# A four-layer graph network on one core: the last scatter in edge order, issued in the stage of the node layers, and the node base beside two edge stages

## The chip, the cores and the metric

One core of one Trainium2 chip runs the kernel. The metric is the device time of one execution in microseconds (us). TensorE, VectorE, ScalarE and GpSimd stand as PE, DVE, ACT and POOL in the profile, SyncE as SP; "SPq" and "POOLq" are the queues of instructions that only issue transfers.

## The reference, cut to what matters

There are 100,000 nodes with 16 features and 50,000 edges, sorted by their target `dst`. Four layers follow each other, each added to its input:

```python
edge_index = jnp.stack([src, dst])
h = relu(layernorm(x));  x = x + L0(h, edge_attr_16, src, dst)      # attention over the edges of a node, summed at dst
h = relu(layernorm(x));  x = x + L1(h, src, dst, edge_weight)       # messages summed at src, and a cubic of x itself
h = relu(layernorm(x));  x = x + L2(h, edge_attr_8, edge_index)     # x @ root_w + root_b, and a message per edge, added at dst
h = relu(layernorm(x));  x = x + L3(h, edge_index)                  # three graph convolutions (16 to 32 to 64 to 128), three dense layers
return x
# one graph convolution: out[n] = relu(dinv[n] * (sum over edges into n of dinv[src] * (y @ W)[src] + ...) + b)
```

A node needs four sums over the edges that end at it: of layer 2 (16 wide) and of the three convolutions (16, 32 and 64 wide), 128 numbers in all. The rest of what a node needs, its row after layers 0 and 1 and the linear part of layer 2 together with the factor dinv, is called the node base.

## The kernel before, in words

The program is a row of stages with a barrier of all engines after each. `setup` builds masks and indices, `features` the first layer norm, `attention` layer 0, `message_sum` layer 1. Then four edge stages compute for every edge the running sums over the edges with the same target: `edge_layer` (el), `gcn_first` (gf), and `gcn_next` twice (tiles g_, first with width 16, then with width 32). `node_base` and `node_gcn` (tiles ng_) end the program.

The edges are padded to 50,176 and lie on 128 partitions with 392 each. The edge stages walk them in 28 chunks, and each chunk has 14 columns. Loops run in passes of two chunks (k = 0 and 1), written once for the first pass and then as a hardware loop. For each chunk POOL issues 14 indirect transfers, which fetch 128 rows each, so 392 in a stage; the indices of a chunk are put in place by SP (el) or by ACT (gf, g_), and a row buffer has two halves, so POOL gathers chunk c+2 when DVE has used chunk c. SP stores the running sums of each chunk into a table in HBM (`t2`, `t3a`, `t3b`, `t3c`; the profile writes `t2` as t_rows).

In `edge_layer` SP goes through each pass in order: the indices of chunk c (L1004), once the gather two chunks earlier is done; the edge attributes `ea` (L1006), once PE is two chunks behind; the store of the sums of chunk c-2 (L134).

`node_base` does two things side by side. The final scatter (fs_): for each of 28 edge chunks SP loads the four tables' rows into `fs_rows` (L1380), 14 rows of 128 numbers on each partition, and POOL writes them with 14 indirect transfers to `final_nodes` (L1393), where only the last edge of a run of equal targets has a valid index (`end_b`), so that one row in HBM holds the node's four sums. The node base (nb_): DVE, ACT and PE work through 784 columns of 128 nodes in 28 chunks of 28 columns, with three layer-norm roots by ACT and one product by PE each.

`node_gcn` walks 56 chunks of 14 columns. SP loads the chunk's rows of `final_nodes` into one of four buffers `ng_f` (L1570); DVE, PE and ACT run the convolutions' and dense layers' steps as a software pipeline with lags up to 4 chunks, and SP stores the result with a lag of 6 (L1574). DVE's first operation on a chunk is L1794. Edges in a chunk of the final scatter are spread over all 128 blocks of the node order, so in this kernel the scatter must have ended before the first node chunk is loaded.

Of the kernel before, what the change touches and what calls it, by code (L numbers as in the profile page):

```python
# [23 lines left out]
P = 128  # L24
# [237 lines left out]
def setup(core, io, d, lanes, m):  # L262
# [32 lines left out]
    with ctx, nc.Block() as block:  # L295
# [36 lines left out]
        def _(v):  # L332
# [16 lines left out]
            st.did(nc.vector.scalar_tensor_tensor(m["end_b"][:], m["ends_not"][:], float(FAR), at_b[:], ALU.mult, ALU.add))  # L349
# [618 lines left out]
def edge_layer(core, io, d, m, lanes, base):  # L968
# [26 lines left out]
    with ctx, nc.Block() as block:  # L995
        @block.sync
        def _(sp):
            sp.dma_start(edge_w[:], io["edge_w"]).then_inc(consts, DMA)
            sp.dma_start(root_w[:], io["root_w"]).then_inc(consts, DMA)
            for i, _ in passes(sp, LOOP):  # L1000
                for k in range(2):
                    a = i * (2 * G) + k * G
                    sp.wait_ge(got[k], i * (G * DMA))
                    sp.dma_start(idx[:, k, :], io["src_b"][:, cols(a, G)]).then_inc(idx_in[k], DMA)  # L1004
                    sp.wait_ge(w_in, (2 * i + k) * NW)
                    sp.dma_start(ea[:, k], io["ea_t"][:, cols(a, G), :]).then_inc(ea_in[k], DMA)  # L1006
                    if not isinstance(i, int):
                        runs.store(sp, d["t2"], 2 * i + k - 2, k)
# [111 lines left out]
def gcn_first(core, io, d, m, lanes, base, qf, dinv, y0):  # L1120
# [4 lines left out]
    runs = Runs(core, sb, "gf_", D, m["run_mask"])  # L1125
    idx, rows = sb("gf_idx", [P, 2, G], I32), sb("gf_rows", [P, 2, G, D])
# [9 lines left out]
    with ctx, nc.Block() as block:  # L1136
        @block.sync
        def _(sp):
            store_runs(sp, d["t3a"], runs)
# [22 lines left out]
        def _(pe):  # L1162
            lanes.tensor(pe, D, True, p_lane, lanes_ready, lanes_turned)

        @block.vector
        def _(v):
            tt = nc.vector.tensor_tensor
            runs.clear(v)
            v.sem_inc(used, 2)
            st = Steps(v, own, STEPS_GF)  # L1170
            for i, _ in passes(v, LOOP):
                st.start_pass(i)
                for k in range(2):
# [12 lines left out]
                    runs.scan(v, adds, c, k)  # L1186
                st.end_pass()
# [4 lines left out]
def store_runs(sp, table, runs):  # L1192

    for i, _ in passes(sp, EC // 2):
        for k in range(2):
# [34 lines left out]
def gcn_next(core, io, d, m, lanes, W, weights, bias, table, sums_d, y, y_out, qf, dinv):  # L1230
# [17 lines left out]
    runs = Runs(core, sb, n_, W2, m["run_mask"])  # L1248
    carry_in, carried = sem(n_ + "carry_in"), sem(n_ + "carried")
# [4 lines left out]
    with ctx, nc.Block() as block:  # L1254
        @block.sync
        def _(sp):
            sp.dma_start(wt[:], weights).then_inc(consts, DMA)
            sp.dma_start(bs[:], bias).then_inc(consts, DMA)
            store_runs(sp, sums_d, runs)
# [663 lines left out]
```

## Time and profile before

| what | us |
|---|---|
| median of three runs (6639.3 to 6655.64) | 6642.95 |
| the profiled execution: its own time | 6650.8 |
| the profiled execution: span from first to last instruction | 6648.9 |
| PE busy in it | 2876.9 (43%) |
| DVE busy | 3957.5 (60%) |
| ACT busy | 1391.3 (21%) |
| POOL busy | 4355.0 (65%) |

The profiled execution took 1.9 us more than its span. The 40 slices of the page show that POOL is busy at six to eight tenths from 2% to 90% of the span and not at all in the last tenth, that PE is at nine tenths only in the last tenth, and that the granted clock of PE is nine tenths or more all the way. An engine's share over the whole span says little here, since each stage has its own limit; the stages are to be read one by one.

### The profile page before, as it was taken

The numbers are of one execution on the slowest core, as the hardware profiler recorded it, in microseconds if no ns is written. First come the engines' busy times: TensorE is split into PE (matmuls) and PEld (weight loads), VectorE is DVE, ScalarE is ACT, GpSimd is POOL, SyncE is SP. The second block draws the span as 40 slices with busy tenths as digits, with TensorE's granted clock in tenths as the row PEclk, the third lists the DMA queues.
The fourth block names the chain that finished last, engine by engine and source line by source line (L and its number), as shares of the span: only waits on it lengthen the run. The fifth ranks groups of instructions, "written<-read, shape, count | busy, mean of one in ns | idle before, by whom it ended". The sixth has DMA issues, their size and how long they took to land. (4 is left out here: it accounts for less than half of the span.)

```text
span 6648.9 us, 56470 instructions
## 1 busy us (share of the span) xinstructions
PE 2876.9 (43%) x11892; PEld 1762.1 (27%) x11892; DVE 3957.5 (60%) x7146; ACT 1391.3 (21%) x3042; POOL 4355.0 (65%) x3928
## 2 busy tenths in 40 slices
PE   0766776666621111110477500022245521129998
PEld 0444444444421111110255300011122211114444
DVE  7888888888875555555376522211122246657886
ACT  1443343333310000000000000001111110005555
POOL 0777777777768888887677577677667757750000
PEclk9999999999999999999999999999999999999999
DMA  5222222222222222222100011112122245532221
GB/s 222 50 54 50 51 54 51 51 50 54 50 56 34 34 33 34 26 34 26 11 15 16 12 13 13 13 18 19 20 30 37 37 87 124 126 108 85 87 87 60
DMA packets 626545, 337.20 MB, mean 51 GB/s; under 512 B 491577, under 2 KB 587283, under 8 KB 625864
## 3 DMA queue, kind: packets, MB, share of 16 engines
q1 hardware_dynamic: 402530, 257.58, 13.3%
q0 software_dynamic: 169920, 55.88, 10.0%
q10 hardware_dynamic: 54054, 23.29, 1.2%
q8 instruction: 14, 0.23, 0.0%
q14 instruction: 27, 0.22, 0.0%
HBM read 190.10 MB, written 152.56 MB: 52 GB/s over the span
## 5 line engine op out<-in xcount | busy, mean ns | idle before, releaser
L614 PE MATMUL p_w<-att_ef,att_w 17*128 17x512 f32 x784 | 704.2, 1074 | 387.8 <-DMA att_ef<-in_ef_t 236.2
L828 POOL DMA_INDIRECT l_nodes<-ms_total,ms_to x392 | 616.3, 1572 | 134.4 <-issue 122.4
L561 POOL DMA_INDIRECT att_xsr<-x_and_h,att_xsi x392 | 431.9, 1102 | 265.8 <-DMA att_xsi<-in_src_s 147.0
L579 POOL DMA_INDIRECT att_nodes<-att_rows,att_end x392 | 494.3, 1261 | 127.1 <-issue 125.4
L570 POOL DMA_INDIRECT att_xdr<-in_x,att_xdi x392 | 474.9, 1212 | 119.5 <-issue 119.5
L859 PE MATMUL p_ms<-one_only,ms_same_before 128*128 128x49 bf16 x392 | 85.7, 219 | 1070.6 <-DVE ms_same_before L948 1070.6
L1316 DVE TENSOR_TENSOR g_a<-g_rows,y 128x224 f32<-128x224 f32 (+1 forms) x56 | 40.6, 725 | 791.6 <-DMA g_rows<-t3a_rows,g_idx 412.4
L1393 POOL DMA_INDIRECT final_nodes<-fs_rows,fs_idx x392 | 403.8, 1030 | 140.7 <-issue 123.4
L1213 POOL DMA_INDIRECT g_rows<-t3b_rows,g_idx x392 | 401.2, 1023 | 136.2 <-issue 125.7
L813 POOL DMA_INDIRECT ms_a<-att_nodes,ms_idx x392 | 396.6, 1012 | 138.4 <-issue 104.5
L1020 POOL DMA_INDIRECT el_rows<-l_nodes,el_idx x392 | 375.9, 959 | 165.5 <-issue 121.7
L1213 POOL DMA_INDIRECT gf_rows<-t_rows,gf_idx x392 | 377.2, 962 | 134.1 <-issue 125.1
L1213 POOL DMA_INDIRECT g_rows<-t3a_rows,g_idx x392 | 376.3, 960 | 134.2 <-issue 124.3
L614 PEld LDWEIGHTS p_w<-att_ef,att_w 17*128 17x128 f32 x784 | 243.1, 325 | 707.2 <-DVE att_mxv L726 353.6
L1057 PE MATMUL p_el_w<-el_edge_w,el_ea 9*128 9x256 f32 x784 | 354.5, 640 | 135.5 <-DVE el_prod L1099 135.5
L623 PEld LDWEIGHTS p_att_out<-att_sel,att_ratio 128*128 128x128 f32 x1568 | 346.4, 333 | 15.5 <-issue 11.8
L623 PE MATMUL p_att_out<-att_sel,att_ratio 128*128 128x16 f32 x1568 | 336.7, 365 | 15.4 <-DVE att_ratio L707 15.4
L859 PEld LDWEIGHTS p_ms<-one_only,ms_same_before 128*128 128x128 bf16 x392 | 46.0, 117 | 1078.0 <-DVE ms_same_before L948 1078.0
L1295 PE MATMUL g_p_turn<-ident,g_agg 128*128 128x128 f32 (+2 forms) x168 | 50.1, 436 | 635.7 <-DVE g_agg L1318 635.7
L1057 PEld LDWEIGHTS p_el_w<-el_edge_w,el_ea 9*128 9x128 f32 x784 | 251.0, 328 | 228.4 <-DVE el_prod L1099 154.9
L647 ACT COPY att_hs<-att_xsr 128x256 f32<-128x256 f32 x392 | 129.3, 400 | 859.0 <-DMA att_xsr<-x_and_h,att_xsi 858.2
L605 PE MATMUL p_hb<-ident,att_hs 128*128 128x128 f32 x784 | 192.9, 427 | 258.7 <-ACT att_hs L647 258.7
(303 smaller groups left out, 7897.2 us busy)
## 6 DMA issues: line engine op xcount, KB each, us to landing
final_nodes<-att_zeros SPq DMA_DIRECT2D x98, 512.0 KB, 2.7
ng_f<-final_nodes SPq DMA_DIRECT2D x56, 896.0 KB, 4.3
ms_srow<-in_src_rows SPq DMA_DIRECT2D x28, 896.0 KB
x_and_h<-ft_row ACTq DMA_DIRECT2D x14, 896.0 KB, 3.6
att_pen<-pen_row SPq DMA_DIRECT2D x98, 128.0 KB, 3.3
t3c_rows<-g_row SPq DMA_DIRECT2D x28, 448.0 KB, 3.1
fs_rows<-t3c_rows SPq DMA_DIRECT2D x28, 448.0 KB
nb_a<-att_nodes SPq DMA_DIRECT2D x28, 252.0 KB
```

The costliest lines, as they stand in the source:

```text
L561: nc.gpsimd.indirect_dma_start(out=xs_rows[:, k, t, :], out_offset=None, in_=d["xh"][:, :], in_offset=bass.IndirectOffsetOnAxis(ap=xs_idx[ ...
L570: nc.gpsimd.indirect_dma_start(out=xd_rows[:, k, t, :], out_offset=None, in_=io["x"][:, :], in_offset=bass.IndirectOffsetOnAxis(ap=xd_idx[ ...
L579: nc.gpsimd.indirect_dma_start(out=d["a0"][:, :], out_offset=bass.IndirectOffsetOnAxis(ap=end_idx[:, k, t:t + 1], axis=0), in_=rows[:, k, ...
L605: mm = nc.tensor.transpose(p_hb[u][:, t * P:(t + 1) * P], hs[:, k, t, u * P:(u + 1) * P], m["ident"][:])
L614: mm = nc.tensor.matmul(p_w[u][:, q, :], weights[:, (2 * q + u) * P:(2 * q + u + 1) * P], ef[:, k, :], start=True, stop=True)
L623: mm = nc.tensor.matmul(p_out[:, t, :], ratio[:, u, t * P:(t + 1) * P], sel[:], start=(u == 0), stop=(u == 1))
L813: nc.gpsimd.indirect_dma_start(out=a0r[:, k, t, :], out_offset=None, in_=d["a0"][:, :], in_offset=bass.IndirectOffsetOnAxis(ap=idx[:, k, t ...
L828: nc.gpsimd.indirect_dma_start(out=d["a1"][:, :], out_offset=bass.IndirectOffsetOnAxis(ap=to_idx[:, g, t:t + 1], axis=0), in_=total[:, g, ...
L1020: nc.gpsimd.indirect_dma_start(out=rows[:, k, t, :], out_offset=None, in_=d["a1"][:, :], in_offset=bass.IndirectOffsetOnAxis(ap=idx[:, k, ...
L1057: mm = nc.tensor.matmul(p_w[(k * NW + q) % 3][:, j * D * D:(j + 1) * D * D], ea[:, k, 2 * q + j, :], edge_w[:], start=True, stop=True)
L1213: nc.gpsimd.indirect_dma_start(out=rows[:, k, t, :], out_offset=None, in_=table[:, :], in_offset=bass.IndirectOffsetOnAxis(ap=idx[:, k, t: ...
L1393: nc.gpsimd.indirect_dma_start(out=d["f"][:, :], out_offset=bass.IndirectOffsetOnAxis(ap=idx[:, k, t:t + 1], axis=0), in_=rows[:, k, t, :] ...
```

## The change

There are four parts.

1. In the final stage, `node_gcn`, POOL now does the final scatter while the node layers run. The edge chunks are now 1,792 neighbours in the sorted order (14 on each partition), so the scatter advances through the nodes in order, and the node order is changed in the same way: a node chunk is 1,792 neighbours. POOL issues the loads of the four tables itself, three chunks ahead, into four buffers. A counter `landed` goes up by one per edge chunk. Before SP loads a node chunk, it loads from SBUF the number of edge chunks which that node chunk needs (`need`) and waits for `landed` to reach it. With these inputs the numbers are 1, 2, 2, 3, 3, 3, 4, ... 27, 27, 28, 28, 28: for node chunk c about c/2 + 1, and the last three need all 28.
2. The stage `node_base` is gone. Its node part is now the class `NodeBase`, one chunk of 28 columns in each pass of `gcn_first` (14 chunks) and of the first `gcn_next` (14 chunks), with one buffer of each kind in place of two.
3. `gcn_first` loads two index rows more and two short tables, and DVE computes the scatter indices (`end_f`) and `need` at its start; `end_b` is no longer computed in `setup`.
4. In `edge_layer` SP loads the indices of a chunk one step earlier, before it waits for PE.

```diff
@@ edge_layer, sync
-            for i, _ in passes(sp, LOOP):
+            def source_idx(i, k):
+                since(sp, got[k], i * (G * DMA))
+                sp.dma_start(idx[:, k, :], io["src_b"][:, cols(i * (2 * G) + k * G, G)]).then_inc(idx_in[k], DMA)
+
+            source_idx(0, 0)
+            for i, last in passes(sp, LOOP, last_apart=True):
                 for k in range(2):
-                    a = i * (2 * G) + k * G
-                    sp.wait_ge(got[k], i * (G * DMA))
-                    sp.dma_start(idx[:, k, :], io["src_b"][:, cols(a, G)]).then_inc(idx_in[k], DMA)
+                    if not (last and k):
+                        source_idx(i + k, 1 - k)
                     sp.wait_ge(w_in, (2 * i + k) * NW)
@@ gcn_first (in gcn_next the same two calls stand in the k == 0 and k == 1 halves of DVE's pass)
+            node.begin(sp)
+            for dst, src in ((at_f, "dst_f"), (next_f, "next_f"), (chunk_from, "dst_from"), (upto, "upto")):
+                sp.dma_start(dst[:], io[src]).then_inc(ends_loaded, DMA)
@@ scalar
+                    if k == 0:
+                        node.scalar(act, i)
@@ vector
                     runs.scan(v, adds, c, k)
+                    if k == 0:
+                        node.vector(v, node_st, i)
+                    else:
+                        node.finish(v, i)
@@ gcn_next, tensor
                     mm.then_inc(out_in, 1)
+                    if node and k == 0:
+                        node.tensor(pe, i, m["ident"][:])
@@ gcn_next, vector
                 aggregate(i, 1, 2 * i + 1)
                 finish(i, 0, 2 * i)
+                if node:
+                    node.vector(v, node_st, i)
                 if not last:
                     aggregate(i + 1, 0, 2 * i + 2)
                 finish(i, 1, 2 * i + 1)
+                if node:
+                    node.finish(v, i)
@@ class NodeBase (vector: the operations of node_base's pass; scalar and tensor as there)
+    def load(self, sp, i):
+        since(sp, self.used, i)
+        at = cols((self.first + i) * 2, 2)
+        for dst, src in ((self.x, self.io["x"]), (self.a0, self.d["a0"]), (self.a1, self.d["a1"])):
+            rows = src[0:NP, :].rearrange("(c p j) w -> p c j w", p=P, j=G)
+            sp.dma_start(dst[:].rearrange("p (c j) w -> p c j w", j=G), rows[:, at, :, :]).then_inc(self.rows_in, DMA)
+    def scalar(self, act, i):
+        if is_first(i):
+            act.wait_ge(self.ones_in, 1)
+        for r in range(3):
+            act.wait_ge(self.var_in, 3 * i + r + 1)
+            self.nc.scalar.activation(self.root[:, r], self.var[:, r], ACT.Sqrt).then_inc(self.root_in, 1)
+        act.wait_ge(self.turn_in, i + 1)
+        self.nc.scalar.copy(self.turned[0:TG * D], self.p_turn[:]).then_inc(self.turned_in, 1)
@@ store_runs
+        if node:
+            node.load(sp, i)
@@ node_gcn, sync
                     sp.wait_ge(used, c + 1)
+                    edge_chunks = sp.value_load(m["need"][0:1, c:c + 1], min_val=1, max_val=EC)
+                    sp.wait_ge(landed, edge_chunks)
+                    sp.dma_start(f[:, c % 4], f_rows[:, c]).then_inc(f_in[c % 4], DMA)
@@ node_gcn, gpsimd (new)
+            def load_rows(e):
+                for src, a, w in parts:
+                    pool.dma_start(rows[:, e % NB, :, a:a + w], src[:, e]).then_inc(row_in[e % NB], DMA)
+
+            def scattered(e):
+                pool.wait_ge(sent[e % NB], (e // NB + 1) * (G * DMA))
+                pool.sem_inc(landed, 1)
+
+            for e in range(NB - 1):
+                load_rows(e)
+            for e in range(EC):
+                pool.wait_ge(row_in[e % NB], (e // NB + 1) * (4 * DMA))
+                for t in range(G):
+                    nc.gpsimd.indirect_dma_start(
+                        out=d["f"][:, :], out_offset=bass.IndirectOffsetOnAxis(ap=m["end_f"][:, e * G + t:e * G + t + 1], axis=0),
+                        in_=rows[:, e % NB, t, :], in_offset=None, bounds_check=NP - 1, oob_is_err=False).then_inc(sent[e % NB], DMA)
+                if e:
+                    scattered(e - 1)
+                if e + NB - 1 < EC:
+                    load_rows(e + NB - 1)
+            scattered(EC - 1)
```

How the instructions move shows best in three places. The first is SP in the loop of `edge_layer`, of before; ISA and REGISTER_ALU rows compute a semaphore's value or wait (the semaphores bear the names of their first use, so these are not to be read):

```order
L1004 DMA el_idx<-in_src_b 128x14
L1005 ISA
L1006 ISA [waits att_hb_out]
L1006 DMA el_ea<-in_ea_t 9x1792
L132 REGISTER_ALU
L134 ISA [waits tables_filled]
L134 DMA t_rows<-el_row 128x224
L1004 ISA [waits cnt_back]
L1004 DMA el_idx<-in_src_b 128x14
```

and of the change:

```order
L1001 DMA el_idx<-in_src_b 128x14
L1008 ISA
L1009 ISA [waits att_hb_out]
L1009 DMA el_ea<-in_ea_t 9x1792
L132 REGISTER_ALU
L134 ISA [waits tables_filled]
L134 DMA t_rows<-el_row 128x224
L83 ISA
L1001 ISA [waits rows_out]
L1001 DMA el_idx<-in_src_b 128x14
```

The two read alike, but the wait ahead of each el_idx is now for the other half (cnt_back, then rows_out), and the indices that it loads are those of the next chunk and not of this one.

The second place is ACT in the loop of the first `gcn_next`; g_idx are the gather's indices of the next pass, g_nb_root and g_nb_turned belong to the node base. Before:

```order
L1275 COPY g_turned<-g_p_turn 112x256
L83 ISA
L1221 ISA
L1221 COPY g_idx<-qf 128x14
L83 ISA
L122 ISA
L122 COPY g_mask<-run_mask 128x480
L126 ISA
L83 ISA
L128 COPY g_row<-g_sums 128x32x14
L1272 REGISTER_ALU
L1275 COPY g_turned<-g_p_turn 112x256
```

and of the change, from the end of the first half of a pass to the second half's indices:

```order
L128 COPY g_row<-g_sums 128x32x14
L1433 ISA
L1434 ACTIVATE g_nb_root<-g_nb_var 128x28
L1433 REGISTER_ALU
L1434 ACTIVATE g_nb_root<-g_nb_var 128x28
L1433 REGISTER_ALU
L1434 ACTIVATE g_nb_root<-g_nb_var 128x28
L1436 COPY g_nb_turned<-g_nb_p_turn 112x512
L1317 REGISTER_ALU
L1320 COPY g_turned<-g_p_turn 112x256
L1262 ISA
L1262 COPY g_idx<-qf 128x14
```

Four operations of the node base, each behind a wait, now stand between the two halves, and the second half's g_idx stands behind them. On PE the node base's transposes and products stand at the same place.

The third place is POOL in the final scatter. Before, a loop over passes in `node_base`, with the loads on SP:

```order
L1390 ISA
L1393 DMA final_nodes<-fs_rows,fs_idx 100352x128 x14
L1389 REGISTER_ALU
L1393 DMA final_nodes<-fs_rows,fs_idx 100352x128 x14
L68 REGISTER_ALU
```

and of the change, the end of the stage of the node layers:

```order
L1601 DMA fs_rows<-t_rows 128x14x16
L1601 DMA fs_rows<-t3a_rows 128x14x16
L1601 DMA fs_rows<-t3b_rows 128x14x32
L1601 DMA fs_rows<-t3c_rows 128x14x64
L1612 DMA final_nodes<-fs_rows,end_f 100352x128 x14
L1601 DMA fs_rows<-t_rows 128x14x16
L1601 DMA fs_rows<-t3a_rows 128x14x16
L1601 DMA fs_rows<-t3b_rows 128x14x32
L1601 DMA fs_rows<-t3c_rows 128x14x64
L1612 DMA final_nodes<-fs_rows,end_f 100352x128 x42
```

Four direct transfers now stand in POOL's own stream behind each 14 scatters (112 in all, 12 of them ahead of the first scatter), and the last three edge chunks have none behind them.

## Rows read from the trace of the kernel before

**Rows 1.** Windows: length, busy PE, PEld, DVE, ACT, POOL, clock, DMA share, GB/s.
```profile
3775.00:4300.00 525.00, 0.67 (x2) 0.27 (x2) 117.51 (x313) 33.01 (x112) 378.78 (x393) 1.00 0.18 12
5394.08:5938.20 544.12, 88.21 (x336) 69.16 (x336) 320.57 (x645) 36.68 (x140) 403.79 (x392) 1.00 0.51 121
5938.20:6648.90 710.70, 629.27 (x3472) 336.64 (x3472) 541.30 (x1347) 383.71 (x784) 0.00 (x0) 1.00 0.24 82
```

**Rows 2.** What POOL's gathers of edge_layer waited for: us in total, times.
```profile
  DVE el_x L1079: 25.7, 11
  DMA el_idx<-in_src_b: 18.0, 3
```

**Rows 3.** Edge_layer, start us and duration; in brackets idle before and releaser.
```profile
3214.71 1.02 POOL L1020 DMA_INDIRECT el_rows<-l_nodes,el_idx  x1 [15.08 <-DMA el_idx<-in_src_b]
...
3437.22 0.34 SPq L1004 DMA_DIRECT2D el_idx<-in_src_b  x1
...
3439.81 0.94 POOL L1020 DMA_INDIRECT el_rows<-l_nodes,el_idx  x1 [2.42 <-DVE el_x L1079]
```

**Rows 4.** Gathers and DVE in gcn_first, two chunks.
```profile
4017.20 0.39 DVE L1176 TENSOR_TENSOR gf_x<-base,gf_rows 128x224 f32<-128x224 f32 x1 [12.60 <-DMA gf_rows<-t_rows,gf_idx]
...
4021.51 0.66 DVE L116 TENSOR_TENSOR_SCAN gf_sums<-gf_mask,y 128x240 f32<-128x240 f32 x1
...
4034.92 0.39 DVE L1176 TENSOR_TENSOR gf_x<-base,gf_rows 128x224 f32<-128x224 f32 x1 [12.75 <-DMA gf_rows<-t_rows,gf_idx]
```

**Rows 5.** First gcn_next: one chunk, then the last gather and the last chunk.
```profile
4505.99 0.54 DVE L1316 TENSOR_TENSOR g_a<-g_rows,y 128x224 f32<-128x224 f32 x1 [14.03 <-DMA g_rows<-t3a_rows,g_idx]
...
4508.11 0.21 ACT L1221 CAST g_idx<-qf 128x14 int32 x1
...
4508.27 1.16 DVE L116 TENSOR_TENSOR_SCAN g_sums<-g_mask,y 128x480 f32<-128x480 f32 x1
...
4511.46 1.12 PE L1301 MATMUL g_p_out<-g_w,g_turned 112*128 112x224 f32 x2
...
4807.60 0.94 POOL L1213 DMA_INDIRECT g_rows<-t3a_rows,g_idx  x1 [0.30 <-issue]
4810.24 0.54 DVE L1316 TENSOR_TENSOR g_a<-g_rows,y 128x224 f32<-128x224 f32 x1 [13.90 <-DMA g_rows<-t3a_rows,g_idx]
```

**Rows 6.** The first chunk of the node base.
```profile
5405.64 0.62 DVE L1452 TENSOR_TENSOR nb_x<-nb_x,nb_a 128x448 f32<-128x448 f32 x1 [10.35 <-DMA nb_a<-l_nodes]
...
5416.69 0.62 DVE L1476 SCALAR_TENSOR_TENSOR nb_h<-nb_xc,nb_rs 128x448 f32<-128x448 f32 x1
...
5418.57 0.59 ACT L1415 COPY nb_turned<-nb_p_turn 112x512 f32<-112x512 f32 x1 [2.27 <-PE nb_p_turn L1427]
...
5419.21 2.05 PE L1431 MATMUL nb_p_lin<-nb_root_w,nb_turned 113*128 113x112 f32 x8 [0.68 <-ACT nb_turned L1415]
```

**Rows 7.** POOL's transfers by line: busy, mean ns, then idle before, releaser.
```profile
L828 POOL DMA_INDIRECT l_nodes<-ms_total,ms_to x392 | 616.3, 1572 | 134.4 <-issue 122.4
...
L579 POOL DMA_INDIRECT att_nodes<-att_rows,att_end x392 | 494.3, 1261 | 127.1 <-issue 125.4
...
L1393 POOL DMA_INDIRECT final_nodes<-fs_rows,fs_idx x392 | 403.8, 1030 | 140.7 <-issue 123.4
```

**Rows 8.** SP's issues in node_base: ns min/median/max.
```profile
L1380 SPq DMA_DIRECT2D fs_rows<-t3b_rows x28: 804/900/1129, 5398.0 to 5897.4; - x28
...
L1383 SPq DMA_DIRECT2D nb_a<-att_nodes x28: 345/345/434, 5401.2 to 5900.9; - x28
```

**Rows 9.** The last stage: first load, first chunk, third last and last chunk.
```profile
5946.79 22.75 SPq L1570 DMA_DIRECT2D ng_f<-final_nodes  x5
...
5951.31 0.39 DVE L1794 TENSOR_TENSOR node_base<-node_base,ng_f 128x224 f32<-128x224 f32 x1 [11.46 <-DMA ng_f<-final_nodes]
...
6582.85 0.39 DVE L1794 TENSOR_TENSOR node_base<-node_base,ng_f 128x224 f32 x1
...
6606.65 0.39 DVE L1794 TENSOR_TENSOR node_base<-node_base,ng_f 128x224 f32 x1
```

More of the change, by code:

```diff
@@ L1162, in _ @@
         def _(pe):
+            for i, _ in passes(pe, LOOP):
+                node.tensor(pe, i, m["ident"][:])
             lanes.tensor(pe, D, True, p_lane, lanes_ready, lanes_turned)
@@ L1168, in _, with final_rows @@
             runs.clear(v)
+            node.clear()
             v.sem_inc(used, 2)
             st = Steps(v, own, STEPS_GF)
+            node_st = Steps(v, node_own, STEPS_NB)
+            def final_rows():
+                e = Steps(v, ends_own)
+                v.wait_ge(ends_loaded, 4 * DMA)
+                e.did(tt(not_end[:], at_f[:], next_f[:], ALU.is_equal))
+                over_chunks = chunk_from[:].rearrange("p (o e) -> p o e", o=1).to_broadcast([1, NC, EC])
+                e.did(tt(below[:], over_chunks, over(upto[:], EC), ALU.is_lt))
+                e.wait()
+                e.did(nc.vector.scalar_tensor_tensor(m["end_f"][:], not_end[:], float(FAR), at_f[:], ALU.mult, ALU.add))
+                e.did(nc.vector.tensor_reduce(covered[:], below[:], AX.X, ALU.add))
+                e.wait()
+                e.did(nc.vector.tensor_scalar(m["need"][:], covered[:], 1.0, None, ALU.max))
+                e.wait()
             for i, _ in passes(v, LOOP):
+                if is_first(i):
+                    final_rows()
                 st.start_pass(i)
@@ L1303, in _ @@
                     mm.then_inc(out_in, 1)
+                    if node and k == 0:
+                        node.tensor(pe, i, m["ident"][:])
             lanes.tensor(pe, W2, True, p_lane, lanes_ready, lanes_turned)
@@ L1335, in _ @@
                 finish(i, 0, 2 * i)
+                if node:
+                    node.vector(v, node_st, i)
                 if not last:
@@ L1556, in node_gcn @@
     tu0_in, tu1_in, tu2_in, h3_in, h4_in, h5_in = (sem(f"ng_{n}") for n in ("tu0_in", "tu1_in", "tu2_in", "h3_in", "h4_in", "h5_in"))
+    NB = 4
+    rows, row_in, sent, landed = sb("fs_rows", [P, NB, G, FW]), [sem(f"fs_row_in{k}") for k in range(NB)], [sem(f"fs_sent{k}") for k in range(NB)], sem("fs_landed")
+    parts, start = [], 0
+    for name in ("t2", "t3a", "t3b", "t3c"):
+        w = d[name].shape[1]
+        parts.append((d[name][1:EP + 1, :].rearrange("(e p j) w -> p e j w", p=P, j=G), start, w))
+        start += w
     loads = [(w1, "w1b"), (w2, "w2b"), (w3, "w3"), (b3, "b3"), (wl1, "wl1"), (bl1, "bl1"), (wl2, "wl2"), (bl2, "bl2"), (wl3, "wl3"), (bl3, "bl3")]
-    f_rows, out_rows = d["f"].rearrange("(p t) w -> p t w", p=P), out.rearrange("(p t) w -> p t w", p=P)
+    f_rows, out_rows = d["f"].rearrange("(c p j) w -> p c j w", p=P, j=G), out.rearrange("(c p j) w -> p c j w", p=P, j=G)
     tiles = lambda c: cols(c * G, G)
```

283 lines of the change are left out of this document (118 added, 165 removed).

## The prediction

> **What bounds the kernel now.** I read the table of slices on the page first: POOL is busy from 2% to 90% of the span, PE is nearly full only behind that. A table of windows over the stages then shows each stage's limit. In `gcn_first` POOL is busy for 378.8 of 525 us and DVE for 117.5; in `node_base` POOL for 403.8 of 544.1 and DVE for 320.6; in `node_gcn` PE for 629.3 of 710.7 and POOL not at all [rows 1]. POOL's 0.3 us between two transfers, which the page calls issue (123.4 us over 391 in the final scatter), comes on top, so 392 transfers fill such a stage: 403.8 + 123.4 = 527 of 544 [rows 1, 7]. The granted clock is 1.00 in all these windows, the higher level of 2.4 GHz, and is no term. So `node_base` and `node_gcn` stand one behind the other with different engines full, and the edge stages leave DVE idle. That is what the change can win. The timelines of the stages then give the single terms; for the last one the question is what POOL pays for loads that it issues itself.
>
> **Removed: the stage `node_base`.** From its first instruction to that of the next stage it takes 5938.20 - 5394.08 = 544.1 us, barrier included [rows 1]. Its work goes elsewhere, below.
>
> **`edge_layer`, indices one step earlier.** POOL waits 13 times for named releasers, 25.7 + 18.0 us in all [rows 2]. One of them, 15.1 us, is the stage's start and stays [rows 3]. The name "el_x" is misleading: SP issues el_idx at 3437.22, POOL starts 2.59 us later at 3439.81 [rows 3], and that DVE operation's semaphore only came last among those that the profile shows. The indices' load is what is late. One chunk earlier it lands before the gather ahead of it has ended. The other 28.6 us go down to 0.3 us each, over 12 waits: -25.0. What is late next is POOL's own issue. If the named DVE operation is the true releaser, this is 0.
>
> **Node base in `gcn_first`.** A chunk of the node base takes DVE from 5405.64 to 5417.31, 11.7 us [rows 6]. A pass of two edge chunks lasts 2 x 17.7 = 35.4 us, set by POOL, and DVE needs 5.0 us per edge chunk [rows 4]. The sum 10 + 11.7 + 0.6 (the last addition) is 22 of 35.4. The order is what matters: SP loads the node rows behind the store of the chunk before, which I put at 4 us into the pass (this chunk's scan ends at 5.0), three issues take up to 0.9 us each [rows 8], and a load lands about 4.5 us after its issue [rows 9], so DVE starts near 10 and ends at 22. The second edge chunk, due at 17.7, waits until 22, its index copy is done near 24.5, and POOL wants that at 34. It is hidden. At the end nothing hides it: the last edge chunk starts 4 us late, and the addition follows: +4.5.
>
> **Node base in the first `gcn_next`.** Here ACT's second index copy stands behind the node base (the second of the places shown above). Let g_a of a pass's second chunk start at 0. The scan ends at 3.4 [rows 5], the node base's h at 15.1, its product on PE ends 3.95 us later at 19.1 [rows 6], since PE's and ACT's second half also stand behind it. From agg to the index copy's end is 2.33 - 1.1 = 1.2 us [rows 5], so the indices are there at 20.3. POOL wants them earlier: its last transfer of a chunk starts 2.64 us before g_a [rows 5], the next gather so 1.4 before it, and ends 17.7 us later at 16.3. It waits 4.0 us in each of 13 passes: +52. At the end, the last chunk's products end at 19.1 + 5.5 in place of 6.6 [rows 5], +18.0, and +0.7 for the addition: +18.7.
>
> **POOL beside more DVE work.** A transfer takes 1030 ns on the average beside the node base [rows 7] and 378.78 / 393 = 964 ns in `gcn_first` [rows 1]. Part of it may be the scatter's own. All of it gives 0.066 x 14 x 28 = +26, the other bound is 0; I take the upper one. DVE's index work at the start of `gcn_first`, five operations, lies beside the first gather of 17.7 us: 0.
>
> **The last stage: scatter and node layers together.** Two node chunks take 2 x (6606.65 - 5951.31) / 55 = 23.8 us [rows 9]. An edge chunk costs POOL 14 x (1.03 + 0.31) = 18.8 us [rows 7] and four loads. Each of these 112 loads has 1,792 separate pieces in SBUF (128 partitions, 14 rows). Before, SP issued them, and no direct transfer from POOL stands in the trace. From below, a load costs what a scatter of 128 rows costs, 1.03 us. From above, in proportion to the pieces, 14 x 1.03 = 14.4 us. The nearest row for the same transfer is SP's own issue: 900 ns for the 1,792 pieces of t3b, 345 for a transfer of 128 pieces, 2.6 times as much [rows 8]. Applied to POOL, 2.6 x 1.03 = 2.7, with the gap L = 3.0 us. I take that. Then an edge chunk takes 18.8 + 12.0 = 30.8 us, more than 23.8, and POOL sets the pace.
>
> The end: the last three node chunks need all 28 edge chunks. POOL's whole stream is 28 x 18.8 + 112 L = 527 + 336. The scatter's landing takes about 2.6 us (as a gather's [rows 5]), the load of the node chunk 4.5, and from the third last chunk to the end it is 6648.90 - 6582.85 = 66.1 [rows 1, 9]. The stage takes 600 + 112 L = 936 us, against 710.7: +225. SP's load of a number and its wait come on its own queue, behind them the stores of results six chunks back; these were due long before and have two buffers: 0.
>
> The Trainium skill, "SBUF — State Buffer", section "Who interferes with whom", says that GpSimd cannot write descriptors while VectorE works in a mode with two ports. The trace has something like it: the scatter of `attention`, where DVE is busiest, takes 1261 ns in place of 1030 [rows 7]. At that price an edge chunk costs 14 x (1.26 + 0.32) = 22.2 us, and the last stage 95 us more. I keep 18.8, measured beside the same buffers.
>
> **The sum**, against the profiled execution's 6650.8: -544.1 - 25.0 + 4.5 + 52 + 18.7 + 26 + 225 = -243, which gives 6408. The profiled execution is 7.9 us above the median of the runs, so 6400 as a median.
>
> **Rivals.**
> - *The pieces cost nothing.* L = 1.3, an edge chunk takes 24.0 us, as long as two node chunks, and only the start is late. The second node chunk needs two edge chunks, of which the counter tells only behind the third: 12 L + 18.8 + 2 x 24.0 + 4.5 = 87 us into the stage, against 5951.31 + 11.9 - 5938.20 = 25. So +62 in place of +225: 6237. For it: SP issues all the pieces in 0.9 us [rows 8]. Against it: POOL computes in software what SP does not, 1.03 us for 128 rows. The Trainium skill, "DMA: Bandwidth & Descriptors", section on the anatomy of one DMA on the SWDGE path, is on its side: one can emit a lot of descriptors before the added cost shows.
> - *The pieces are paid one by one, and it is slower.* The place is POOL's queue in the last stage. The scatter with an addition, which also has to read its 128 targets, takes 1572 ns, 0.54 more than one without [rows 7]. If that is the price of 128 pieces, a load costs 1.03 + 13 x 0.54 = 8.1 us and L = 8.4; the stage takes 600 + 941 = 1541 us, +830 in place of +225: 7005. It decides from L = 5.2 on, a load of 4.9 us, where 600 + 112 L - 711 eats the 468 that the rest gains. Against it: the addition may cost for other reasons, and regular addresses should be cheaper than indexed ones. In full proportion it would be 7710.
> - *The node base isn't hidden.* If in both edge stages POOL waits for the whole of a node chunk, 16.5 us in 27 passes, that is +445 in place of 52: near 6795. Against it: 22 of 35.4 us, and two buffers of rows.
> - *The overlap isn't there* (each node chunk waits as for the whole scatter). The numbers of the wait (1, 2, 2, 3 ... 28) exclude it.
>
> **Chances.** POOL's loads between 1.3 and 4.9 us: 0.50. Free loads: 0.13. Paid by pieces, over 4.9 us: 0.34. Node base not hidden: 0.03. The likeliest case has 6400 and its own range is 6240 to 6640. The whole range reaches from free loads, 6235, to 8.1 us each, 7005; what lies above (some 0.14) and below (0.03) is left out. A measurement of this kernel tells 0.3% from no change. Faster: 0.13 and nearly all of 0.50, 0.62; within 0.3% 0.02; slower 0.36.
>
> **What would show it.** In the changed kernel's profile: no stage between the last `gcn_next` and the node layers; el_idx gone from POOL's waits in `edge_layer`; no wait of POOL in `gcn_first` beyond 0.3 us, and one of 4 us per pass ahead of a g_idx gather in the first `gcn_next`; POOL's direct transfers in the last stage, whose mean is the number that decides; POOL busy to near the end there and SP's node loads released by it, the last at some 66 us from the end. A mean of 1 us, or one over 4.9, would make the prediction wrong, each in its own direction, as would POOL idle in the last stage.

## The result and the profile after

The changed kernel takes 6227.06 us (median of 4 runs, 6214.76 to 6229.3), the kernel before 6643.68 (median of 4 as well): a ratio of 0.9365 (95% interval 0.9351 to 0.9378), 416 us less. The profiled execution took 6227.99 us with a span of 6226.2. That is faster, as forecast (6400), but below the low end of the range (6235).

Windows over the stages of the changed kernel, from `gcn_first` to the last; the columns are those of [rows 1].

```profile
3759.40:4298.60 539.20, 44.77 (x170) 34.87 (x170) 283.16 (x642) 50.79 (x168) 391.83 (x394) 1.00 0.23 32
4298.60:4907.60 609.00, 175.29 (x450) 100.57 (x450) 250.42 (x496) 70.62 (x168) 400.03 (x393) 1.00 0.22 33
4907.60:5467.64 560.04, 266.65 (x562) 130.49 (x562) 155.88 (x228) 94.52 (x138) 404.06 (x393) 1.00 0.27 35
5467.64:6226.20 758.56, 629.68 (x3472) 336.80 (x3472) 541.65 (x1347) 383.80 (x784) 542.14 (x504) 1.00 0.49 137
```

The last row is what the change is about. PE is busy for the same 629 us as in [rows 1], and beside it POOL now works 542 us where it stood still. The stage grew by 47.9 us, from 710.7 to 758.6, and a stage of 544.1 us is gone. The clock is 1.00 in all four.

What POOL's direct loads cost in the last stage, the number on which the prediction hung: the trace's listing of line 1601, min/median/max of one in ns, first and last start.

```profile
L1601 POOL DMA_DIRECT2D fs_rows<-t_rows x28: 1082/1136/1152, 5468.2 to 6071.5; - x28
L1601 POOL DMA_DIRECT2D fs_rows<-t3a_rows x28: 1080/1122/1122, 5469.3 to 6072.6; - x28
L1601 POOL DMA_DIRECT2D fs_rows<-t3b_rows x28: 1084/1084/1093, 5470.4 to 6073.8; - x28
L1601 POOL DMA_DIRECT2D fs_rows<-t3c_rows x28: 1082/1084/1093, 5471.5 to 6074.8; - x28
```

1.08 to 1.14 us each, with no gap of 0.3 us between two of them. The prediction had taken L = 3.0 with the gap. The timeline of the stage's start, then of its end, shows what the 47.9 us are.

```profile
5468.15 1.15 POOL L1601 DMA_DIRECT2D fs_rows<-t_rows  x1 [7.81 <-DVE ng_tu L1794]
...
5481.80 1.08 POOL L1601 DMA_DIRECT2D fs_rows<-t3a_rows  x1 [3.86 <-issue]
...
5485.33 1.03 POOL L1612 DMA_INDIRECT final_nodes<-fs_rows,end_f  x1 [0.30 <-issue]
...
5502.05 0.97 POOL L1612 DMA_INDIRECT final_nodes<-fs_rows,end_f  x1 [0.30 <-issue]
...
5507.73 1.02 POOL L1612 DMA_INDIRECT final_nodes<-fs_rows,end_f  x1 [0.30 <-issue]
...
5510.12 0.33 SPq L1589 DMA_DIRECT2D ng_f<-final_nodes  x1
...
5515.05 0.39 DVE L1837 TENSOR_TENSOR node_base<-node_base,ng_f 128x224 f32<-128x224 f32 x1 [45.75 <-DMA ng_f<-final_nodes]
...
5524.46 1.15 POOL L1612 DMA_INDIRECT final_nodes<-fs_rows,end_f  x1 [0.30 <-issue]
...
5539.18 0.39 DVE L1837 TENSOR_TENSOR node_base<-node_base,ng_f 128x224 f32<-128x224 f32 x1 [13.76 <-DMA ng_f<-final_nodes]
...
6132.68 0.97 POOL L1612 DMA_INDIRECT final_nodes<-fs_rows,end_f  x1 [0.30 <-issue]
6134.92 0.33 SPq L1589 DMA_DIRECT2D ng_f<-final_nodes  x1
...
6160.06 0.39 DVE L1837 TENSOR_TENSOR node_base<-node_base,ng_f 128x224 f32 x1
...
6183.86 0.39 DVE L1837 TENSOR_TENSOR node_base<-node_base,ng_f 128x224 f32 x1
```

The first node chunk starts 5515.05 - 5467.64 = 47.4 us into the stage, where [rows 1, 9] give 13.1: +34.3. The second follows 24.1 us later in place of 11.9: +12.2. The other 54 intervals last 644.7 us, 11.9 each, as before (+1.3), and from the last node chunk to the end it is 42.3 us in both kernels. So PE and DVE set the pace from the third node chunk on. The third last node chunk (the 6160.06 row), which needs the whole scatter, is loaded at 6134.92, right behind the last scatter, and used only 25 us later: POOL was in time. But only just, for an edge chunk costs it 14 x (1.070 + 0.305) + 4 x 1.105 = 23.7 us, and two node chunks take 23.8.

The account by stages, each from its first gather (or first instruction) to that of the next:

| stage | before | after | difference | predicted |
|---|---|---|---|---|
| up to `edge_layer` | 3214.7 | 3215.1 | +0.4 | 0 |
| `edge_layer` | 569.2 | 544.3 | -24.9 | -25.0 |
| `gcn_first` | 523.4 | 539.2 | +15.8 | +17.5 |
| first `gcn_next` | 527.7 | 609.0 | +81.3 | +83.7 |
| second `gcn_next` | 559.1 | 560.0 | +0.9 | 0 |
| `node_base` | 544.1 | gone | -544.1 | -544.1 |
| last stage | 710.7 | 758.6 | +47.9 | +225 |
| span | 6648.9 | 6226.2 | -422.7 | -243 |

(The 26 us for slower transfers are halved between the two edge stages.) All but 3 of the 180 us by which the sum missed lie in one line. Below, the "tail" of an edge stage is the time from its last gather to the first gather of the next stage.

### The profile page after: what moved, and what is told of

It reads as the page before. It is cut to its first block and busy times, and to the rows that moved or that the text cites. A ratio compares the mean times of both kernels' runs of the same rounds, so it can differ in the third digit from the quotient of the medians.

```text
span 6226.2 us, 55884 instructions
## 1 busy us (share of the span) xinstructions
PE 2870.9 (46%) x11892; PEld 1764.9 (28%) x11892; DVE 3963.1 (64%) x7151; ACT 1389.0 (22%) x3014; POOL 4533.0 (73%) x4040
## 5 line engine op out<-in xcount | busy, mean ns | idle before, releaser
L1254 POOL DMA_INDIRECT g_rows<-t3a_rows,g_idx x392 | 398.4, 1016 | 175.9 <-issue 121.2
L1612 POOL DMA_INDIRECT final_nodes<-fs_rows,end_f x392 | 419.3, 1070 | 119.5 <-issue 119.5
L812 POOL DMA_INDIRECT ms_a<-att_nodes,ms_idx x392 | 401.9, 1025 | 138.1 <-issue 104.6
L1254 POOL DMA_INDIRECT gf_rows<-t_rows,gf_idx x392 | 390.2, 995 | 133.8 <-issue 124.9
L725 DVE TENSOR_TENSOR att_mxv<-p_w,att_hb 128x1024 f32<-128x1024 f32 x196 | 236.9, 1220 | 55.0 <-DVE att_num L748 37.4
```

The source lines that it names most:

```text
L725: tt(mxv[:, u, 1:3], p_w[u][:], hb[:, u:u + 1].to_broadcast([P, 2, W]), ALU.mult).then_inc(x_done, 1)
L812: nc.gpsimd.indirect_dma_start(out=a0r[:, k, t, :], out_offset=None, in_=d["a0"][:, :], in_offset=bass.IndirectOffsetOnAxis(ap=idx[:, k, t ...
L1254: nc.gpsimd.indirect_dma_start(out=rows[:, k, t, :], out_offset=None, in_=table[:, :], in_offset=bass.IndirectOffsetOnAxis(ap=idx[:, k, t: ...
L1612: nc.gpsimd.indirect_dma_start(out=d["f"][:, :], out_offset=bass.IndirectOffsetOnAxis(ap=m["end_f"][:, e * G + t:e * G + t + 1], axis=0), ...
```

## The experiments

They ran on three other chips, on which the kernel before takes 6616 to 6619 us (medians), so ratios to it, each taken on one chip, are compared (0.9365 is the changed kernel's), and lengths of stages in the traces. One thousandth is 6.6 us.

**Cut each load in two.**

```
 for src, a, w in parts:
-    pool.dma_start(rows[:, e % NB, :, a:a + w], src[:, e])
+    for j in (0, HG):
+        pool.dma_start(rows[:, e % NB, j:j + HG, a:a + w], src[:, e, j:j + HG])
```

> The changed kernel with each of POOL's 112 direct loads cut into two of 7 tiles each: 224 loads of 896 pieces, the same bytes and pieces in all. Theory: a direct load costs POOL about 1.1 us whatever its pieces are. Then an edge chunk takes POOL 23.15 + 4 x 1.1 = 27.5 us, more than the 23.8 of two node chunks, POOL's stream ends at 5468 + 665.5 + 112 x 1.1 = 6257, and with 2.6 us of landing, 6.4 of the node chunk's load and 66.1 from the third last chunk on the kernel takes about 6330 us. Rival: the price goes by pieces, 0.55 us for half of them; POOL's stream and the time stay at 6227.

Measured in one execution, so without an interval: 6264.74 us against 6617.61, ratio 0.9467. The last stage takes 5427.14 to 6262.70, 835.6 us, 77 more than in the changed kernel. The listing of the loads:

```profile
L1602 POOL DMA_DIRECT2D fs_rows<-t_rows x56: 993/1007/1024, 5427.6 to 6108.0; - x56
L1602 POOL DMA_DIRECT2D fs_rows<-t3c_rows x56: 958/981/1022, 5433.2 to 6113.5; - x56
```

Half the pieces cost 0.98 to 1.01 us by their records, which overlap, and 0.93 us from one start to the next, not 0.55: the rival is out, most of a load is a price of its own. And with 7.5 us of loads to an edge chunk POOL does set the pace: between node chunks in the middle of the stage intervals of 16 to 27 us appear in place of 11.9. The size of the expectation (+103 us) missed. POOL's stream lasted 743.9 us, not 665.5 + 123.2 = 788.7. Without the scatters and their gaps (415.5 + 119.4 us) 209 us are left for the loads, so two halves take 1.87 us, not 2.2, which is 37 us; there was no hole of 3.9, and the scatters were 4 us faster. Behind the last scatter 91.2 us followed, not 75: the last three edge chunks have no loads behind them, POOL catches up there, and the node chunks that wait are those of the middle.

**Other numbers of pieces.** The edit in words; it leaves out the right order of the rows, so what is scattered is not in its place:

```
+fs_whole: t2 of one chunk as 14 * 16 elements in a row      -> 128 pieces
+t2, t3a: pieces of 16 elements                                -> 1792 each
+t3b, t3c: pieces of 16 elements, 32 apart in SBUF             -> 3584, 7168
```

> The changed kernel with other numbers of pieces for each table, the same bytes in rows that stand in another order (so what is scattered is not in its place), and a fifth load of t2 in whole blocks: 128 pieces of 896 B, 1792 of 64 B for t2 and t3a, 3584 of 64 B for t3b, 7168 of 64 B for t3c. Theory: all five loads cost POOL about 1.1 us, 24.2 us an edge chunk, and the time rises by 10 to 40 us if the DMA engines keep up with 1.75 times the pieces, more if they do not. Rival: the price has a part per piece that 1792 of them did not show: the 7168 of t3c then cost well over 1.1 us, in proportion 4.4 us, and the 128 of the whole block under 1.08.

The listings of the five loads:

```profile
L1602 POOL DMA_DIRECT2D fs_whole<-t_rows x28: 561/609/624, 5437.7 to 6108.3; - x28
L1606 POOL DMA_DIRECT2D fs_rows<-t_rows x28: 1090/1140/1143, 5438.3 to 6108.9; - x28
L1606 POOL DMA_DIRECT2D fs_rows<-t3a_rows x28: 1080/1087/1094, 5439.4 to 6110.0; - x28
L1606 POOL DMA_DIRECT2D fs_rows<-t3b_rows x28: 1547/1547/1554, 5440.5 to 6111.1; - x28
L1606 POOL DMA_DIRECT2D fs_rows<-t3c_rows x28: 2480/2480/2487, 5442.0 to 6112.6; - x28
```

This is the price list: 0.61 us for 128 pieces, 1.09 to 1.14 for 1792, 1.55 for 3584, 2.48 for 7168. Bytes don't set it: t3c costs 1.08 us in 1792 pieces and 2.48 in 7168, and at 1792 pieces t3c, with four times the bytes of t3a, costs no more. From 1792 on a piece costs (2480 - 1087) / 5376 = 0.26 ns. Neither text was right in full: the rival's part per piece is there, some 0.26 ns x 1792 = 0.47 us of the 1.09, and the larger part is fixed, so four times the pieces cost 2.3 times and not four times as much. The kernel took 6266.8 us in one execution, ratio 0.9470, the last stage 827.9 us, with 6.9 us of loads an edge chunk in place of 4.4 and two holes of 8.8 and 7.3 us among the loads ahead of the first scatter.

**The rows loaded once.** What is left out: from the fifth edge chunk on, POOL scatters the rows of the first four again.

```
-            for e in range(NB - 1):
+            for e in range(NB):
                 load_rows(e)
...
-                if e + NB - 1 < EC:
-                    load_rows(e + NB - 1)
```

> The changed kernel, where POOL loads the rows of the first four edge chunks alone and the other 24 chunks scatter those same rows again: 16 direct loads in place of 112. Theory: the loads lie beside the node layers, which PE and DVE bound at 11.9 us a chunk, and cost the time nothing; POOL ends about 106 us earlier, and the time falls only by what the first two node chunks wait less, 0 to 5 us. Rival: they hold up the node layers by POOL's pace or by the DMA queues; the time falls by 10 us or more.

Measured: 0.9362 (0.9346 to 0.9377), the same as the changed kernel. The window of its last stage, columns as above:

```profile
5435.10:6190.20 755.10, 629.29 (x3472) 336.62 (x3472) 543.18 (x1347) 383.70 (x784) 427.15 (x408) 1.00 0.34 109
```

POOL works 115 us less, the DMA engines are busy for 0.34 of the stage in place of 0.49, and the stage is 3.5 us shorter. The last 54 intervals between node chunks sum up to 644.6 us, with the loads to 644.7: at 1.1 us the loads beside the node layers are hidden whole. The 3.5 us come from the first two node chunks. The edit also changes the start, since all sixteen loads now stand ahead of the first scatter, which begins 23.9 us after the first load and not 17.2; the first node chunk is 2.1 us later for it, and the second follows after 18.7 us in place of 24.1. What stands against the kernel before, 755.1 - 710.7 = 44 us, is the late start of these two chunks alone.

**Each load cut in three.**

```
+    for j, n in ((0, 5), (5, 5), (10, 4)):
+        pool.dma_start(rows[:, e % NB, j:j + n, a:a + w], src[:, e, j:j + n])
```

> The changed kernel with each of POOL's 112 direct loads cut in three (5, 5 and 4 tiles): 336 loads of about 0.9 us, so that a table's rows cost POOL some 2.7 us an edge chunk, what the prediction had taken for one load. Theory: the sum's form was right and the price alone wrong. POOL sets the pace with 19.25 + 10.8 = 30 us an edge chunk, its stream lasts 32 + 28 x 19.25 + 25 x 10.8 = 841 us, and with some 74 us behind it the last stage takes 900 to 915 us in place of 758.6, as 600 + 112 x 2.7 = 902 has it: about 150 us more than the changed kernel. Rival: the node layers hide part of that too, or the DMA queues add to it: under 875 or over 940 us for the stage.

Measured: ratio 0.9586 (0.9568 to 0.9603), the last stage 899.9 us. It is the experiment for the form of the sum. POOL's stream lasted 805.6 us; without the scatters and their gaps (408.9 + 119.4) 277.3 us are left for the loads, over 112 loads of a table L = 2.48, near the 2.7 that the prediction took for a load without its gap. The formula gives 600 + 112 x 2.48 = 877. Of its parts POOL's stream comes out (805.6 us, against 527 + 277 = 804), what is behind the last scatter doesn't: 93.8 us, against 2.6 + 4.5 + 66.1 = 73. The node layers were behind by then: the third last node chunk was loaded at 6240.7 and used 26.4 us later. The window of the stage:

```profile
5433.40:6333.30 899.90, 662.05 (x3472) 349.46 (x3472) 546.75 (x1347) 385.34 (x784) 686.26 (x728) 0.93 0.38 116
```

POOL is the bound now, and the granted clock, 1.00 in the changed kernel's stage, is 0.93 over this one; PE needs 662 us for the work of 630. How much of the 23 us between 877 and 899.9 belongs to that stays open.

**The indices of `edge_layer` back in their old place.**

```
-            source_idx(0, 0)
...
-                    if not (last and k):
-                        source_idx(i + k, 1 - k)
+                    source_idx(i, k)
```

> The changed kernel with the order of SP's issues in edge_layer as it was before. Theory: the late load of the indices was what POOL waited for, and the time rises by 25 us (6252). Rival: the DVE operation named in the trace was the true releaser and the 25 us came from something else; the time stays at 6227.

Measured: 0.9402 (0.9386 to 0.9417), 0.0037 or 24.5 us more than the changed kernel. POOL's waits in the stage, us in total, times, longest:

```profile
POOL el_rows L1021 <- DVE el_x L1080: 24.5, 10, 2.7
POOL el_rows L1021 <- DMA el_idx<-in_src_b: 21.8, 6, 15.7
```

and those of the changed kernel:

```profile
POOL el_rows L1023 <- DMA el_idx<-in_src_b: 15.6, 2, 15.3
```

With the early load only these 15.6 us are left, nearly all of them the stage's start. An earlier load could not have taken these waits away if the DVE operation that the trace names had been their releaser.

**No node base.** Left out: node base and root, constants stand in their place.

> The changed kernel without the node base: gcn_first and the first gcn_next leave it out, and the last stage works with constants in its place. Theory: what the node base costs in the two edge stages is what they grew by against the kernel before, 15.8 us in gcn_first and 81.3 in the first gcn_next, and all of it goes: about 97 us less than the changed kernel, 6130 where that takes 6227 (a ratio of 0.922 to the kernel before), with gathers back at 960 ns on the average. Rival: the slower gathers (995 and 1016 ns) come from the other table layout of the change and stay; then some 35 of the 97 us stay.

Measured: 0.9212 (0.9197 to 0.9226), 101 us less than the changed kernel. `gcn_first` takes 525.4 us and the first `gcn_next` 528.1. The gathers of both, from the page (busy, mean ns, idle before):

```profile
L1245 POOL DMA_INDIRECT gf_rows<-t_rows,gf_idx x392 | 379.3, 968 | 133.9 <-issue 124.9 <-DVEq L1181 8.9
L1245 POOL DMA_INDIRECT g_rows<-t3a_rows,g_idx x392 | 376.6, 961 | 134.5 <-issue 124.1 <-DVEq L1354 9.4 <-ACT g_idx L1253 0.9
```

In the changed kernel they take 995 and 1016 ns. So the slower gathers come from the node base beside them, not from the new layout of the tables and nodes, which this kernel keeps.

**ScalarE's index copy first.**

```
                     if not last:
-                        place_indices(nc, act, i + 1, k, qf, idx, idx_in, got)
+                        if not (node and k):
+                            place_indices(nc, act, i + 1, k, qf, idx, idx_in, got)
+                        if node and k == 0:
+                            place_indices(nc, act, i + 1, 1, qf, idx, idx_in, got)
...
                     if node and k == 0:
                         node.scalar(act, i)
```

> The changed kernel, where in the first gcn_next ScalarE copies the indices of a pass's second chunk ahead of the node base's part (it waits for that chunk's gathers alone). Theory: the 45 us that POOL waited for this copy go, the 17.6 us of the stage's tail stay: 6182, ratio 0.930. Rival: DVE, which holds the second chunk's aggregation behind the node base, is late next, and POOL waits for the buffer of rows instead: less than 20 us gained.

Measured: 0.9295 (0.9281 to 0.9309). The page's group of the first `gcn_next`, of the changed kernel:

```profile
L1254 POOL DMA_INDIRECT g_rows<-t3a_rows,g_idx x392 | 398.4, 1016 | 175.9 <-issue 121.2 <-ACT g_idx L1262 45.3 <-DVEq L1363 9.3
```

and of this one:

```profile
L1254 POOL DMA_INDIRECT g_rows<-t3a_rows,g_idx x392 | 391.8, 999 | 134.3 <-issue 120.1 <-DVEq L1366 9.4 <-DVE g_a L1372 2.7
```

The 45.3 us are gone, and DVE, next in line, costs 2.7. The stage falls from 609.0 to 561.8 us; its tail stays, 46.0 us against 45.0.

**Two chunks ahead.**

```
-            for e in range(NB - 1):
+            for e in range(NB - 2):
...
-                if e + NB - 1 < EC:
-                    load_rows(e + NB - 1)
+                if e + NB - 2 < EC:
+                    load_rows(e + NB - 2)
```

> The changed kernel, where POOL loads the rows of two edge chunks ahead in place of three. Theory: the first scatter starts 8 us earlier (one chunk's four loads, 4.4 us, and the 3.9 us hole within the first twelve), each later one too, and node chunks one and two with them; from there PE and DVE set the pace: 8 us less, 6219, ratio 0.9353. Rival: rows loaded later land too late for their scatter, POOL waits in each chunk, and nothing or less than nothing is gained.

Measured: 0.9363 (0.9350 to 0.9376), which tells nothing. The traces do: the last stage takes 754.5 us in place of 758.6, half of what I expected. POOL's first load and first scatter in the timeline:

```profile
5431.81 1.14 POOL L1601 DMA_DIRECT2D fs_rows<-t_rows  x1 [7.87 <-DVE ng_tu L1794]
...
5446.25 1.03 POOL L1612 DMA_INDIRECT final_nodes<-fs_rows,end_f  x1 [5.76 <-DMA fs_rows<-t3c_rows]
```

The eight loads are out in under 9 us, but the first chunk's rows have not landed, and POOL waits 5.8 us: 14.4 us to the first scatter, against 17.2. The four loads taken away had been hiding a landing.

**All three costs at once.**

```
-                    if node and k == 0:
-                        node.scalar(act, i)
+                if node and not last:
+                    node.scalar(act, i)          # PE likewise, behind both edge chunks
...
             lanes.vector(...)
+            node.vector(v, node_st, LOOP - 1)    # in gcn_first too
+            node.finish(v, LOOP - 1)
...                                               # and POOL's loads as in "Two chunks ahead"
```

> The changed kernel with its three remaining costs taken out: on PE and ScalarE the node base's part of a pass of the first gcn_next stands behind both chunks; in the last pass of both edge stages the whole node base stands behind the lane carries, beside the last store; and POOL loads two chunks ahead in the last stage. Theory: 45 us of waits for indices, 17.6 + 3 us of tails and 8 us of the last stage's start go: 6153, ratio 0.9253. Rival: the node base's last chunk takes DVE, ScalarE and PE 16 us behind the carries, longer than the store and the carries' addition last, and sets the end of both stages: 15 to 20 us less is gained.

Measured: 0.9269 (0.9256 to 0.9281). 17 us better than with the indices alone, 11 short of the 0.9253 expected. It is the rival by its place; its size was 13 us in the two tails (below) and not 15 to 20. The end of `gcn_first` in the timeline:

```profile
4246.24 0.94 POOL L1261 DMA_INDIRECT gf_rows<-t_rows,gf_idx  x1 [0.30 <-issue]
...
4257.11 1.98 POOL L142 DMA_INDIRECT t3a_rows<-lane_carry,head_row  x1 [9.92 <-DMA t3a_rows<-gf_row]
...
4271.34 0.62 DVE L1502 TENSOR_TENSOR node_base<-gf_nb_x,gf_nb_p_lin 128x448 f32<-128x448 f32 x1 [3.98 <-PE gf_nb_p_lin L1462]
...
4275.03 0.98 POOL L1261 DMA_INDIRECT g_rows<-t3a_rows,g_idx  x1 [15.95 <-DVEq L1374]
```

The carries' addition starts at 4257.11 and takes 2 us; the node base's last chunk holds the stage open until 4271.34. The tail is 28.8 us, against 25.2 in the changed kernel and 22.1 in the kernel before; in the first `gcn_next` 34.0, against 45.0 and 27.4.

**One pass ahead.**

```
+            node.vector(v, node_st, 0)           # while POOL gathers the first rows
+            aggregate(0, 0, 0)
+            node.finish(v, 0)
...
-                    node.vector(v, node_st, i)
+                if node and not last:
+                    node.vector(v, node_st, i + 1)
...                                               # ScalarE and PE likewise, and POOL's loads as in "Two chunks ahead"
```

> The changed kernel with the node base one pass ahead in both edge stages: chunk 0 before the loop, while POOL gathers the first rows, chunk i+1 in pass i, none in the last pass; on PE and ScalarE of the first gcn_next behind both edge chunks; and POOL's loads two edge chunks ahead in the last stage. Theory: nothing of the node base is left behind the last gather, so the gaps between the stages fall back to those of the kernel before, 22.1 us ahead of the first gcn_next (28.8 with the last chunk behind the carries) and 27.4 behind it (34.0): 13 us less than with it there, ratio 0.925, about 77 us less than the changed kernel. Rival: the node base of the first passes holds up the first gathered rows, as its own rows land late, and what the tail gains the start loses: ratio 0.927.

Measured: 0.9251 (0.9239 to 0.9264), 1.2% less than the changed kernel and the fastest of those that leave nothing out. The two tails are 21.7 and 27.4 us, those of the kernel before. POOL's waits from the end of `gcn_first` to that of the first `gcn_next`:

```profile
POOL t3b_rows L142 <- DMA t3b_rows<-g_row: 14.4, 1, 14.4
POOL t3a_rows L142 <- DMA t3a_rows<-gf_row: 9.8, 1, 9.8
POOL g_rows L1260 <- DVEq L1373: 9.4, 1, 9.4
POOL g_rows L1260 <- ACT g_idx L1268: 0.6, 2, 0.3
```

and in the changed kernel:

```profile
POOL t3b_rows L142 <- DMA t3b_rows<-g_row: 32.0, 1, 32.0
```

POOL waits 14.4 us for the last store of t3b in place of 32.0. The first `gcn_next` still needs 543.4 us against 527.7: its gathers take 1000 ns beside the node base, 0.039 x 392 = 15 us more than the 961 without it.

## Why the prediction was right and wrong, step by step

- *`node_base` removed, -544.1*: right, and nothing of it came back elsewhere.
- *`edge_layer`, -25.0*: right by its mechanism, the late load; -24.9 by the trace and 24.5 us by undoing it.
- *`gcn_first`, +4.5 and half of +26*: +15.8 came. The gathers grew by 392 x (0.995 - 0.962) = 13 us, and the tail by 3.1. POOL waits for nothing new there, as worked out.
- *First `gcn_next`, +52, +18.7 and half of +26*: right in place and kind, 45.3 us in 13 waits for ScalarE's index copy (4.0 us each were forecast, 3.5 came), 17.6 us of tail, and 22 us of slower gathers where the half of +26 had 13, less the 3 us of usual gaps (124.3 to 121.2) that these waits replace. That the total, +83.7 against +81.3, came so near is in part luck: the waits were put 7 us too high and the gathers 9 too low.
- *The price of POOL's loads, L = 3.0*: the step that failed. The prediction took the ratio of two of SP's issues, 2.6, and put it on the price of POOL's indirect transfer, 1.03 us. Both halves were wrong. A direct load of 128 pieces costs POOL 0.61 us, not 1.03, and 1792 pieces in place of 128 cost 1.8 times that, which gives 1.1. The end of the range that a scatter's price gave, L = 1.3, was near, and it was called free loads and given 0.13. The trace of the kernel before had a warning beside the row that was read. The other three loads of the same chunk also have 1792 pieces each, and SP's issues of them were:

```profile
L1380 SPq DMA_DIRECT2D fs_rows<-t_rows x28: 383/384/673, 5394.4 to 5896.0; - x28
L1380 SPq DMA_DIRECT2D fs_rows<-t3a_rows x28: 684/730/2842, 5395.1 to 5896.5; - x28
L1380 SPq DMA_DIRECT2D fs_rows<-t3c_rows x28: 625/750/856, 5398.9 to 5898.6; - x28
```

So with the same number of pieces SP's issue lasts 384 to 900 ns, 1.1 to 2.6 times the 345 of a transfer of 128, and the number of pieces alone does not set it. The ratio came from the dearest of the four; t2's 384 would have given 1.1 x 1.03 + 0.3 = 1.4 for L.
- *What bounds the last stage*: with L = 3.0 the prediction had POOL set the pace; at 1.1 it is PE and DVE, with a tenth of a microsecond to spare per edge chunk. The loads cut in three show that the sum was of the right form for the price it was fed, 23 us short: 877 for 899.9.
- *The lowest case, +62*: it was the true one, at +47.9. Its second node chunk should have started 87 us into the stage and did so at 71.5. The prediction held the counter back to behind the third edge chunk's scatters, as the program's order has it. But SP's first load was let go at 5510.12, while POOL was still busy with the second chunk's scatter (5507.73 to 5525.6): POOL's queue works waits and increments ahead of its transfers. The release follows the start of the next edge chunk's scatters: SP's first load comes 2.4 us behind the first scatter of the second chunk here, and 2.3 to 2.4 us behind it in the kernels with two chunks ahead (5468.57, 5470.97), the rows loaded once (5477.46, 5479.78), the loads cut in two (5475.66, 5478.09) and in three (5491.61, 5494.03), though these put that scatter at different times. Those 15 us put the time 8 under the low end of a range that began at this case's own value.

The Trainium skill, "DMA: Bandwidth & Descriptors", section on the anatomy of one DMA on the SWDGE path, says that many descriptors can be emitted before the added cost shows. The runs agree in the main: 14 times the pieces cost 1.8 times as much, 1.1 us for 1792 against 0.61 for 128.

The Trainium skill, "SBUF — State Buffer", section "Who interferes with whom", has GpSimd and VectorE lock each other out of a pair of ports that they share. Next to it the prediction weighed the price of `attention`'s scatter, 1261 ns, for the last stage. The scatter took 1070, with 975 as its median and single ones up to 1818: 101 ns on the average above the least of 969, where that price would be 292 above it. The trace fits with an interference between the two engines: the 310 scatters beside which DVE was busy for more than half of their time took 1094 ns on the average, the other 82 977. No run shows that the ports are the reason.

## What to carry to other kernels

Where a term is 112 times an unknown price, its two ends are two different kernels, one bound by POOL and one by PE and DVE; ask first from which price the bound changes, and give the case on either side its chance by the nearest row of the same kind, not by a ratio taken on another engine; and where several rows show the same kind of transfer, read all of them before one is used as a price. When work is tucked into another stage's idle time, read in the order of each in-order queue what then stands behind it (an index copy, the last store): running it one pass ahead, in the idle time before the first data, costs nothing at either end. And a range's end needs room around the case that it is built on.

## What the runs showed of the hardware

- A direct load issued by POOL costs it 0.61 us for 128 pieces, 0.93 from start to start for 896, 1.1 for 1792, 1.55 for 3584 and 2.48 for 7168, whatever the bytes, and stands against the next without the 0.3 us that lie between two indirect ones.
- Nine loads of 1792 pieces in a row went out back to back, the tenth started 3.9 us late with no releaser that the profile shows (5481.80 above). Eight in a row show no such hole. It does not go by the number of loads: 24 half loads and 36 third loads in a row show none, and of the loads with other numbers of pieces the seventh was 8.8 us late, behind six with 14,592 pieces in 7 us. What sets it stays open.
- Beside work that keeps DVE busy POOL's gathers are slower, though neither waits for the other: 1016 ns with the node base in the first `gcn_next`, 961 without. In the changed kernel's stage the 174 gathers beside which DVE was busy for more than half of their time took 1084 ns on the average, the other 218 963; in the kernel before 76 took 1025 and 316 944. It is not spread evenly; one gather beside DVE's scan and the addition of the node base took 1.77 us among neighbours of 0.95.
- Where PE had to wait for node chunks in the last stage the mean granted clock of the stage was lower, 1.00 in the changed kernel, 0.96 with the loads cut in two and 0.93 in three, and PE's busy time for the same work rose from 630 to 646 and 662 us. In the kernel with the loads cut in two the lower level, 1.2 GHz, was granted in stretches of 7 to 17 us.
- POOL's queue raises a counter ahead of the indirect transfers that stand before it in the program: some 15 us ahead in the last stage, 2.3 to 2.4 us behind the start of the first of these transfers in five kernels.
